# A ternary weight quantiser on VectorE: one compare fused into the subtraction, the other moved ahead of a wait, and the sign of the result turned

### Which function is being tuned?

```python
# layer 1: recurrent mixer
u = einsum(layernorm(x), W_in) + b_in ; gu = gamma * u
h_t = exp(lambda_log) * h_{t-1} + gu_t          # scan over 2048 steps
x = x + layernorm(einsum(h, W_out) + b_out + layernorm(x))
# layer 2: feed-forward with quantised weights and activations
def _quant_weight(w):
    s = clip(mean(abs(w)), 1e-5, None)
    return clip(round(w / s), -1.0, 1.0) * s     # ternary times a scale
def _quant_act(x):
    scale = 127.0 / clip(max(abs(x), axis=-1), 1e-5, None)
    return clip(round(x * scale), -128.0, 127.0) / scale
def _bitlinear(x, w): return einsum('bsi,oi->bso', _quant_act(x), _quant_weight(w))
h = gelu(_bitlinear(layernorm(x), w1)); x = x + layernorm(_bitlinear(h, w2))
```

### What does the change do?

`tern` compares first, from the staged chunk into `t1b`, and only then waits for the transposes. The second compare and the subtraction become one instruction, whose result goes to `t2b`, and the transposes read `t2b`. The result is (w <= -thr) - (w >= thr), the negative of the ternary value; the scale that is later multiplied into the products (`sflv`, from `qth[:, 2:3]`) is negated to match.

```diff
-                        iq = v.tensor_copy(qth[:, 2:3], qssc[:])
+                        iq = v.tensor_scalar(qth[:, 2:3], qssc[:], -1.0,
+                                             None, op0=ALU.mult)
...
                             v.wait_ge(sem("s0_thr"), 48 * (w + 1))
+                            v.tensor_scalar(t1b[:], qstg[q % 2][:], thrv[w][:],
+                                            None, op0=ALU.is_ge)
                             if c2 >= 1:
                                 v.wait_ge(sem("s0_xb"),
                                           16 * pieces_through(c2 - 1))
-                            v.tensor_scalar(t1b[:], qstg[q % 2][:], thrv[w][:],
-                                            None, op0=ALU.is_ge)
-                            v.tensor_scalar(t2b[:], qstg[q % 2][:], nthrv[w][:],
-                                            None, op0=ALU.is_le)
-                            it = v.tensor_tensor(t1b[:], t1b[:], t2b[:],
-                                                 op=ALU.subtract)
+                            it = v.scalar_tensor_tensor(
+                                t2b[:], qstg[q % 2][:], nthrv[w][:], t1b[:],
+                                op0=ALU.is_le, op1=ALU.subtract)
                             inc("s0_tern", it)
...
-                            xin = t1b[:]
+                            xin = t2b[:]
...
-                            xin = t1b[:, 1024 * j:1024 * (j + 1)]
+                            xin = t2b[:, 1024 * j:1024 * (j + 1)]
```

### Where does the old version spend its time?

How to read it: one execution, slowest core, us unless ns; L and a number is a source line. 1 busy time by engine, 2 the same in 40 slices (tenths; PEclk the granted TensorE clock), 3 DMA queues, 4 the chain that set the end, 5 groups by cost and what they waited for, 6 DMA issues and landing times.

```text
span 4665.8 us, 40455 instructions; the slowest of 8 cores (4638.8 to 4665.8 us)
## 1 busy us (share of the span) xinstructions
PE 2785.2 (60%) x11916; PEld 1545.3 (33%) x12080; DVE 2945.9 (63%) x2660; ACT 1673.6 (36%) x2053; POOL 201.5 (4%) x372
## 2 busy tenths in 40 slices
PE   5656543434366635544555445554455279999998
PEld 4445432333355522222222222222222134444444
DVE  5767765565567748877888778887888512223232
ACT  1333322222234425555555555555555301111111
POOL 0000000000000000000000000000000000000000
PEclk8777766666677767777777777777777689999999
DMA  3333344445521121122111221112211276666665
GB/s 128 120 97 115 112 134 120 97 126 137 134 73 55 55 106 59 54 63 63 61 58 56 63 63 61 57 56 63 63 61 57 88 136 150 154 152 153 154 151 130
DMA packets 537186, 447.34 MB, mean 96 GB/s; under 512 B 473206, under 2 KB 473208, under 8 KB 524424
## 3 DMA queue, kind: packets, MB, share of 16 engines
q1 hardware_dynamic: 479624, 184.58, 18.6%
q0 software_dynamic: 57344, 260.15, 16.6%
HBM read 193.02 MB, written 151.00 MB: 74 GB/s over the span
## 4 chain that ended last, share of the span: by engine, by line
PE 41%; DVE 13%; DMA 5%; another core or an unknown queue 2%; issue 2%; ACT 1%; DVEq 0%; ACTq 0%; SPq 0%; POOL 0%; POOLq 0%
PE ps_h L911 22%; PE ps_f L1023 19%; DVE amh L148 6%; DMA qdT<-qd 4%; DVE bd L148 3%; DVE cd L148 2%; DVE qd L148 2%; ACT h_b L148 1%; DMA r2B<-r2scr 1%; DVE irc L148 0%; DVEq L135 0%; DVE sch_all L148 0%; DVE bn L148 0%; DVEq L832 0%
## 5 line engine op out<-in xcount | busy, mean ns | idle before, releaser
L911 PE MATMUL ps_h<-w1T,qdT 128*128 128x512 bf16 x4014 | 1025.4, 419 | 983.2 <-DMA qdT<-qd 977.3
L911 PEld LDWEIGHTS ps_h<-w1T,qdT 128*128 128x128 bf16 x4096 | 429.6, 106 | 1578.9 <-issue 1191.6
L1023 PE MATMUL ps_f<-w2T,qhT 128*128 128x512 bf16 x4014 | 882.3, 380 | 96.5 <-DMA qhT<-qhscr 92.0
L148 ACT ACTIVATE h_b<-ps_h,zerov,g3s 128x512 f32<-128x512 f32 x512 | 397.9, 777 | 569.7 <-PE ps_h L911 569.7
L1023 PEld LDWEIGHTS ps_f<-w2T,qhT 128*128 128x128 bf16 x4096 | 401.4, 98 | 577.5 <-issue 96.0
L735 PE MATMUL ps_u<-lnT,winT 128*128 128x256 f32 x2048 | 389.6, 371 | 225.4 <-ACT gu L148 187.7
L148 DVE BATCH_NORM_STATS2 bn<-ffn 128x6 f32<-128x512 f32 x128 | 88.8, 694 | 599.3 <-ACT ffn L148 592.7
L735 PEld LDWEIGHTS ps_u<-lnT,winT 128*128 128x128 f32 x2048 | 375.7, 281 | 245.3 <-issue 242.4
L148 DVE TENSOR_TENSOR bh<-y0h,r16h 128x4096 bf16<-128x4096 f32 x64 | 283.2, 4426 | 208.6 <-ACT r16h L148 208.6
L723 PE MATMUL ps_t<-identt,ln1f 128*128 128x128 f32 x512 | 114.1, 396 | 478.5 <-ACT ln1f L148 353.5
L148 ACT ACTIVATE y0h<-h_b,halfv,sch_all 128x4096 f32<-128x4096 f32 x64 | 243.2, 3801 | 358.7 <-DVE sch_all L148 358.7
(11 more groups left out here) (101 smaller groups left out, 2465.8 us busy)
## 6 DMA issues: line engine op xcount, KB each, us to landing
qstg<-w SPq DMA_DIRECT2D x64, 1024.0 KB, 5.6
qhscr<-qh_b POOLq DMA_DIRECT2D x64, 1024.0 KB, 5.1
x_buf<-x POOLq DMA_DIRECT2D x32, 1024.0 KB, 6.2
r2scr<-r2b POOLq DMA_DIRECT2D x64, 512.0 KB, 2.9
r2B<-r2scr POOLq DMA_DIRECT2D x64, 512.0 KB, 5.8
r2C<-r2scr POOLq DMA_DIRECT2D x64, 512.0 KB, 4.9
y<-outb POOLq DMA_DIRECT2D x64, 512.0 KB, 3.0
w1tscr<-wtp SPq DMA_DIRECT2D x32, 256.0 KB, 2.6
```

The source lines that it names most:

```text
L148: ins = f(*a, **k)
L911: last = t.matmul(ps_h[q % 6][:], qdTv[ta % 2][:, j, :], w1v[:, j, 512 * hs:512 * (hs + 1)], start=(j == 0), stop=(j == DT - 1))
L1023: last = t.matmul(pslice, qhTv[ta % 2][:, j, :], w2v[:, j, 512 * half:512 * (half + 1)], start=(j == 0), stop=(j == HT - 1))
```

### How fast was the old version?

| what | value |
|---|---|
| time, median of 2 runs | 4687.34 us (4656.59 to 4718.09) |
| profiled execution: its time, its span | 4667.32 us, 4665.8 us |
| spans of the 8 cores | 4638.8 to 4665.8 us |
| busy: PE, DVE, ACT | 2785.2, 2945.9, 1673.6 us |
| DVE busy from 600 to 750 us of the span | 89.14 of 150 us |
| DVE busy from 1320 to 1480 us | 111.72 of 160 us |
| first and last ternary compare start | 601.1 and 1311.5 us |
| mean granted PE clock, 600 to 1320 us | 0.65 to 0.68 of full |

### What was expected?

DVE's program order, with its waits for transposes, was taken to bound stage A's blocks. Savings of 36 us at 21 waits and 3.5 us at 11 chunks sum to 40 us, giving 4627 or 4647 us; forecast 4634 us, range 4600 to 4675.

### What happened to the run time?

New time over old: 0.9912, so faster.

| | before | after |
|---|---|---|
| median of all runs | 4666.84 us (36 runs) | 4625.61 us (37 runs) |
| ratio, 95% interval | 1 | 0.9912, 0.989 to 0.9934 |
| span of the profiled execution, slowest core | 4665.8 us | 4615.7 us |
| ternary part, median of 8 cores (range) | 717.4 us (711.8 to 720.7) | 678.1 us (673.2 to 680.5) |
| DVE waiting there for transposes, median of 8 cores | 203.9 us, 21 waits | 175.2 us, 21 waits |

What follows compares the result with a forecast made beforehand.

Steps and rivals of the forecast that it cites:

- The bound: Stage A: DVE's program order bounds each block, so work cut behind a wait for transposes shortens the block by as much.
- The main term: Stage A, 21 waits for transposes: first compare (1.29 us) hides in the wait; with the fusion 1.7 us each, 36 us.
- What the 11 chunks without a wait pay: Stage A, other 11 chunks: no wait hides the compare; 3.7 us in place of 4.0, 3.5 us saved together.
- The fusion: Stage A, behind the wait: second compare and subtraction become one operation, estimated at 2.29 us for 2048 elements.
- The sign costs nothing: Negation replaces a copy of one element at no cost; stages B1 and B2 do the same operations on negated weights.
- The danger named: Stage A: early compare delays transposes, 21 waits ending 3 us later; 63 us added against 40 saved, kernel 4710 us.
- The base: Whole kernel before: profiled 4667 us gives 4627 us, median 4687 us gives 4647 us; its two runs 61 us apart.

### Why was the prediction right?

The prediction worked out 40 us less and forecast 4634 us; the kernel took 4625.6 us, 41 us less (ratio 0.9912; its interval, 0.989 to 0.9934, is 31 to 51 us). That 40 and 41 agree to a microsecond is partly luck. The mechanism is borne out by the length of the stretch of stage A in which the weights are made ternary, from the first compare to the end of the last operation, here called the ternary part: 39.3 us less, by the median of the 8 cores.

- **The bound, right.** It held that each block of the recurrent stage is set by DVE's program order, with the wait for the previous chunk's transposes inside it. Running the compare, 1.39 us with its gap, a second time behind that wait for each of the 32 chunks made the ternary part 45.2 us longer than in the kernel after, where 32 x 1.39 = 44.5 us was expected.
- **The main term, right, and the main cause of the gain.** A compare of 1.29 us and its gap of 0.10 us now run on DVE while the previous chunk's transposes are in flight, at 21 of 32 chunks. With this move alone, nothing fused and the sign kept, the ternary part fell from 717.4 to 689.2 us, 28.2 us of the 39.3 (from 717.4 to 678.1) that the whole change saved there, and the kernel's ratio was 0.9927. DVE's waits for transposes fell from 203.9 to 175.2 us.
- **What the 11 chunks without a wait pay, right.** At 11 of the 32 chunks, nearly all the first of their block, the transposes have long landed and no wait follows the early compare. Doing the compare twice ahead of the wait cost 15.6 us, and 11 x 1.39 = 15.3: hidden at 21 chunks, paid at 11.
- **The fusion, small, as priced.** With the fusion alone the ternary part fell by 8.2 us. The prediction counted its share in two places, 1.7 us per wait and 0.3 per free chunk, and priced the fused operation at 2.29 us for 2048 elements from rows of the same operation at 1024 and 4096. It took 2.35. The rows had an immediate (a constant in the instruction) as scalar and this one reads one value per partition, for which other rows of the trace before show 0.06 us more (195 and 254 ns for the same operation on 128x64). With 2.35 the prediction's sum is 21 x 1.66 + 11 x 0.27 = 38 us, and 39.3 were measured. What made up the 1.5 us is open; the ternary part of single cores lay between 673.2 and 680.5 us.
- **The sign costs nothing, right.** With the ternary values positive again the ternary part was 678.0 us, and stages B1 and B2, which work on the ternary weights, were the same within 0.5 us.
- **The danger named, not met.** It feared that DVE's early work might delay the transposes, 3 us at each wait. A wait and what runs hidden ahead of it took together 9.71, 9.73 and 9.74 us with none, one and two compares there.
- **The base.** The level was uncertain because the two runs before lay 61 us apart. 36 runs put the kernel before at 4666.8 us, so the 4647 us that the prediction worked out from the median of the two would have been 21 us high; the 4627 us that it worked out from the profiled run of 4667 us held. The forecast of 4634 us lay between the two and comes from no mechanism.

### What carries over to other kernels?

Where an engine waits in program order for a buffer to come free, look at which of the operations behind the wait touch that buffer, and move the others ahead. Here the first compare did write that buffer; sending the last result, which is what the transposes read, to the other scratch buffer made the compare free to move. Moved, it was worth 28 us, and one instruction fused away 8. A fusion is priced by the time of the new instruction, not by the number that go: two at 1.29 and 1.23 us became one at 2.35. To learn whether a wait is on the path, add a known instruction once behind it and once ahead of it and compare the length of the stage.

### What did the runs show of the hardware that was not expected?

The fused compare-and-subtract of 2048 elements took 2351 ns with one fp32 and one bf16 input, where the compare alone took 1286 and the bf16 subtraction 1225.

A scalar read per partition costs DVE some 59 ns over an immediate in the trace before. The first line multiplies by 127.0, the second by `sflv` (engine, operation, count: ns min/median/max, first to last start us; shape):

```profile
L148 DVE TENSOR_SCALAR tnt<-g3s x1: 195/195/195, 1682.6 to 1682.6; 128x64 f32<-128x64 f32 x1
L148 DVE TENSOR_SCALAR g3s<-g3s,sflv x1: 254/254/254, 1684.5 to 1684.5; 128x64 f32<-128x64 f32 x1
L148 DVE TENSOR_SCALAR tmp<-r2b,bn2r x64: 752/753/756, 116.8 to 1678.1; 128x1024 f32<-128x1024 f32 x64
L148 DVE TENSOR_SCALAR t<-ffn,rstd4c,bias x64: 811/811/815, 3789.3 to 4658.3; 128x1024 f32<-128x1024 f32 x64
```

The last two have one and two such scalars, and differ by 58 ns. The fused operation took 60 ns more than the 2291 between the prediction's two sizes. No run changed this operand alone.

In two of the seven profiled executions two neighbouring cores ran stage B2 slower than the others: 925.8 and 925.7 us in place of 869.0 on cores 2 and 3 with the order alone changed, 916.3 and 916.5 us on cores 6 and 7 with the extra compare behind the wait. The granted clock of the first case, core 2, by windows of 100 us (busy us and instructions of PE, PEld, DVE, ACT and POOL, granted clock, DMA share, GB/s):

```profile
3900.00:4000.00 100.00, 99.38 (x376) 41.43 (x381) 24.02 (x42) 10.75 (x18) 5.70 (x11) 0.81 0.50 126
4000.00:4100.00 100.00, 99.45 (x437) 44.43 (x445) 26.80 (x48) 12.55 (x21) 7.09 (x14) 0.96 0.57 145
4100.00:4200.00 100.00, 99.50 (x455) 45.30 (x463) 29.25 (x50) 12.55 (x21) 8.53 (x16) 1.00 0.60 152
```

PE was busy throughout, and the matmuls begun in 100 us fell from 455 at a granted clock of 1.00 to 376 at 0.81. Core 3 had the same clocks in the first two windows (0.81 and 0.96), while cores 0 and 1 of the same die had 1.00 in both, with 465 matmuls each. The Trainium skill, page "TensorE: Matmul & The Clock Gate", section "Seeing it yourself", names a third state of 13/16 (0.81) beside the two levels of its table, which takes "the whole die" while three or more cores run dense matmuls. The level agrees with the trace. That it takes the whole die doesn't for stage B2, where it took two cores of four, in two executions of seven, though all cores ran the same work. In one more execution, the one with the ternary values positive again, the clock was lower on all four cores of a die, in stage A: 0.62 to 0.73 from 1320 to 1600 us on cores 4 to 7, beside 0.78 to 0.81 on cores 0 to 3. What sets it off stays open; the spans of whole executions hence say less than the length of the stage in question, which is why the ternary part carries the verdicts here. In that last execution the stretch from the end of the ternary part to the last `r2b` took 366 to 401 us on the four cores, beside 353 to 354 on the others. Open is also why that stretch takes about 353 us on some cores and about 362 on others at the usual clock (in the kernel after five cores between 353.2 and 354.0, one at 354.5, two at 361.8 and 361.9); in the kernel before the cores lay between 355.4 and 361.8.
